# Attention outputs of layers 1 to 3 transposed on VectorE instead of TensorE; first-layer gating on GpSimd and negated maxima on ScalarE, with new instruction orders

### What does this kernel compute?

```python
def attend(q, k, v):                       # every layer, S and X
    s = einsum("qd,kd->qk", q, k) / sqrt(16)
    # layer 0, X only: softmax over the 16 largest scores of a row alone
    return softmax(s) @ v
x = x + gate * (attend(...) @ w_out + b_out)          # S, X
# MLP of layer 0:  (silu(h @ w_a + b_a) * (h @ w_b + b_b)) @ w_m2 + b_m2     "gating"
# MLP of layers 1 to 3:  gelu(h @ w1 + b1) @ w2 + b2
```

### Which lines change?

In layers 1 to 3 the steps `o`, `out_turn`, `out_back` and `ot` are gone. VectorE transposes the output bank in squares of 32x32 into an SBUF buffer (`sq`), divides by the row sums and transposes the result in squares again, into one of two buffers `oT`. The output of a head is placed so that the squares come out in order. The bias of the values is added when they are copied (`ve`). In layer 0 the product of the MLP's halves (`um`) goes from VectorE to GpSimd, with a second bias-and-copy on ScalarE; the negated maximum of the top-k step goes from VectorE to ScalarE. The early chunks of the modulation each have a row buffer of their own. The lists of all engines are new, and have eight spans where there were six.

```diff
-SPANS = (1, PAIRS, 2 * PAIRS, 3 * PAIRS, N - 2)
+SPANS = (1, PAIRS - 1, PAIRS, 2 * PAIRS, 3 * PAIRS - 1, 3 * PAIRS, N - 2)
 ORDER = {
...
+def squared(l):
+    return l > 0
...
+    if kind in ("o", "out_turn", "out_back", "ot"):
+        return not squared(l)
+    if kind == "sq":
+        return squared(l)
...
+                elif kind == "um":          # GpSimd
+                    wait(pool, "ua", g, M, i)
...
+                    nc.gpsimd.tensor_tensor(hid[:, i, :], act_a[:, i % 2, :], act_b[:, i % 2, :], ALU.mult).then_inc(s["um"], 1)
...
+                    nc.scalar.activation(negm[:, r, :], top[:, r % 2, :, 0], ACT.Copy, scale=-SCALE).then_inc(s_negm, 1)
...
                         nc.scalar.activation(act_a[:, i % 2, :], src[:, 0:2 * T], cfg["act"],
-                                             bias=biasT[:, col + i:col + i + 1]).then_inc(s["ua"], 1)
+                                             bias=biasT[:, col + i:col + i + 1])
+                        nc.scalar.activation(act_b[:, i % 2, :], src[:, 2 * T:4 * T], ACT.Identity,
+                                             bias=biasT[:, col + FC + i:col + FC + i + 1]).then_inc(s["ua"], 1)
...
-                nc.vector.tensor_scalar(negm[:, r, :], top[:, 0, :, 0], -SCALE, None, ALU.mult)
...
+                        if biased:
+                            ins = nc.vector.tensor_tensor(vaug[:, a, q, :, 0:D], values,
+                                                          bv[:, a, :].rearrange("p (h d) -> p h d", h=H), ALU.add)
+                        else:
+                            ins = nc.vector.tensor_copy(vaug[:, a, q, :, 0:D], values)
...
+                elif kind == "sq":
+                    wait(dve, "V", g, a, i)
+                    if NTH["sq", g, a, i] > 1:
+                        dve.wait_ge(s["on"], NTH["on", g, a, i] - 1)
+                    nc.vector.transpose(squares, work_bank(("V", g, a, i))[:, :]).then_inc(s["sq"], 1)
+                elif kind == "on" and squared(l):
+                    wait(dve, "sq", g, a, i)
+                    rows_free(dve, g, a, i)
+                    by_head = squares.rearrange("p (h x) -> p h x", x=DP)
+                    link(nc.vector.reciprocal(rsum[:, :], by_head[:, :, D]))
+
+                    link(nc.vector.tensor_tensor(
+                        normed.rearrange("p (n e d) -> p e n d", e=2, d=D),
+                        squares.rearrange("p (e n x) -> p e n x", e=2, x=DP)[:, :, :, 0:D],
+                        rsum[:, :].rearrange("p (e n) -> p e n", e=2).unsqueeze(3).to_broadcast([P, 2, H // 2, D]), ALU.mult))
+                    nc.vector.transpose(oT[:, UNIT_NO[g, a, i] % 2, :, :].rearrange("p c t -> p (c t)"), normed).then_inc(s["on"], 1)
...
-                elif kind == "um":
-                    wait(dve, "ua", g, M, i)
-                    if i == 0 and g > 0:
-                        wait(dve, "down", g - 1, M, 1)
-                    col = BROW[l] + B_F + FC + i
-                    nc.vector.scalar_tensor_tensor(hid[:, i, :], work_bank(("up", g, M, i))[:, 2 * T:4 * T],
-                                                   biasT[:, col:col + 1], act_a[:, i % 2, :],
-                                                   ALU.add, ALU.mult).then_inc(s["um"], 1)
...
-                    wait(pe, "ot", g, a, i)
+                    wait(pe, "on" if squared(l) else "ot", g, a, i)
```

More of the change, by code:

```diff
@@ new lines @@
+        """t.X5-1 t.X6-1 q.X0+0 t.X7-1 mch.M6+0 S.X0+0 V.X1-1 mtn.M5+0 t.S0+1 out_turn.X1-1 v.X0+0 grp.M4+0
+        out_back.X1-1 grp.M0+1 t.S1+1 out_proj.X1-1 t.S2+1 t.S3+1 x_turn.S0+2 ctx_turn.X0+1 down.M1-2
+        x_turn.M0-1 V.S0+1 t.X0+0 grp.M1+1 out_turn.S0+1 up.M0-1 t.X1+0 up.M1-1 S.S1+1 up.M2-1 t.X2+0 up.M3-1
+        t.X3+0 mtn.M6+0 up.M4-1 V.X0+0 S.X1+0 t.S4+1 t.S5+1 t.S7+1 t.S6+1 out_turn.X0+0 q.S0+2 out_back.S0+1
+        mch.M5+1 V.S1+1 out_back.X0+0 k.S0+2 out_turn.S1+1 out_proj.S0+1 up.M5-1 grp.M2+1 up.M6-1 out_back.S1+1
@@ new lines @@
+        up.M7-1 t.X4+0 out_proj.S1+1 out_proj.X0+0 grp.M3+1 v.S0+2 down.M0-1 S.S0+2 x_turn.X0+1 k.X0+1""",
+        """t.X5-1 t.X6-1 q.X0+0 t.X7-1 S.X0+0 V.X1-1 out_turn.X1-1 t.S0+1 out_back.X1-1 x_turn.S0+2 out_proj.X1-1
+        v.X0+0 t.S1+1 t.S2+1 down.M1-2 t.S3+1 t.X0+0 x_turn.M0-1 V.S0+1 t.X1+0 k.S0+2 up.M0-1 S.S1+1 t.X2+0
+        up.M1-1 up.M2-1 t.X3+0 up.M3-1 S.X1+0 t.S4+1 V.X0+0 t.S5+1 t.S6+1 t.S7+1 out_turn.X0+0 up.M4-1 V.S1+1
+        out_back.X0+0 q.S0+2 t.X4+0 out_proj.S0+1 up.M5-1 up.M6-1 up.M7-1 out_proj.S1+1 S.S0+2 out_proj.X0+0
@@ new lines @@
+        down.M0-1""",
+        """t.X5-1 t.X6-1 t.X7-1 S.S0+1 ctx_turn.X0+0 x_turn.X0+0 V.X1-1 t.S0+1 k.X0+0 q.X0+0 out_turn.X1-1 v.S0+1
+        t.S1+1 out_back.X1-1 t.S2+1 S.X0+0 out_proj.X1-1 t.S3+1 x_turn.S0+2 v.X0+0 down.M1-2 t.X0+0 x_turn.M0-1
+        V.S0+1 S.S1+1 t.X2+0 t.X1+0 up.M0-1 up.M1-1 up.M2-1 t.X3+0 up.M3-1 up.M4-1 V.X0+0 S.X1+0 t.S5+1 t.S4+1
+        q.S0+2 t.S6+1 t.S7+1 t.X4+0 out_proj.S0+1 V.S1+1 k.S0+2 up.M5-1 up.M6-1 up.M7-1 out_proj.X0+0
+        out_proj.S1+1 down.M0-1""",
@@ new lines @@
+        """t.X5-1 t.X6-1 t.X7-1 S.S0+1 x_turn.X0+0 V.X1-1 t.S0+1 k.X0+0 q.X0+0 v.S0+1 t.S1+1 t.S2+1 S.X0+0
+        out_proj.X1-1 t.S3+1 x_turn.S0+2 v.X0+0 down.M1-2 t.X0+0 x_turn.M0-1 V.S0+1 S.S1+1 t.X2+0 t.X1+0 up.M0-1
+        up.M1-1 up.M2-1 t.X3+0 up.M3-1 V.X0+0 S.X1+0 t.S5+1 t.S4+1 q.S0+2 t.S6+1 t.S7+1 t.X4+0 out_proj.S0+1
+        V.S1+1 k.S0+2 out_proj.X0+0 out_proj.S1+1 down.M0-1""",
+        """t.X5-1 down.M1-2 t.X6-1 t.X7-1 S.S0+1 V.X1-1 x_turn.X0+0 k.X0+0 out_proj.X1-1 x_turn.S0+2 v.S0+1 t.S0+1
@@ new lines @@
+        t.S1+1 x_turn.M0-1 q.X0+0 up.M0-1 up.M1-1 up.M2-1 up.M3-1 S.X0+0 down.M0-1 t.S2+1 t.S3+1""",
+        """t.X0-1 V.S0+0 t.X1-1 t.X2-1 S.S1+0 v.X0-1 q.S0+1 out_proj.S0+0 t.X3-1 t.S4+0 t.S5+0 k.S0+1 V.X0-1 S.X1-1
+        t.S6+0 t.S7+0 up.M2-2 up.M3-2 V.S1+0 t.X4-1 k.X0+0 t.X5-1 v.S0+1 t.X6-1 out_proj.S1+0 t.X7-1
+        out_proj.X0-1 V.X1-1 down.M0-2 x_turn.X0+0 S.S0+1 out_proj.X1-1 q.X0+0 t.S0+1 x_turn.S0+2 t.S1+1
+        down.M1-2 t.S3+1 x_turn.M0-1 t.S2+1 S.X0+0 up.M0-1 up.M1-1""",
+        """out_proj.X1-3 V.S1-1 v.S0+0 up.M1-4 up.M2-4 t.X4-2 t.X5-2 out_proj.S1-1 t.X6-2 out_proj.X0-2 S.S0+0
@@ L92 @@
+        t.X7-2 x_turn.X0-1 up.M3-4 q.X0-1 V.X1-2 t.S0+0 t.S2+0 x_turn.M0-3 down.M0-4 S.X0-1 t.S1+0 t.S3+0
+        down.M1-4 t.X1-1 t.X0-1 V.S0+0 S.S1+0 q.S0+5 v.X0-1 t.X2-1 k.S0+2 t.X3-1 k.X0+0 out_proj.S0+0 up.M0-3
+        t.S4+0 V.X0-1 S.X1-1 t.S5+0 t.S6+0 t.S7+0""",
     ),
     "act": (
-        """norm.X0+0 h.X0+0 e.S0+1 qe.X0+0 e.S1+1 me.M2+3 ch.X0+1 xe.X0+0 me.M5+0 xe.X1+0 e.S2+1 xe.X2+0 e.S3+1
-        me.M6+0 h.S0+2 xe.X3+0 e.X0+0 o.S0+1 e.X1+0 e.X2+0 ke.S0+2 qe.S0+2 norm.S0+3 e.X3+0 me.M0+8 e.S4+1
@@ new lines @@
+        e.S7+1 ke.S0+2 o.S1+1 me.M6+0 xe.X5+0 norm.S0+3 ot.X0+0 xe.X6+0 ot.S1+1 e.X4+0 xe.X7+0 ke.X0+1 norm.X0+1
+        me.M4+2 me.M5+1 h.X0+1""",
+        """e.X5-1 e.X6-1 qe.X0+0 e.X7-1 o.X1-1 xe.X0+0 me.M5+0 e.S0+1 go.M4+0 ot.X1-1 e.S1+1 go.M0+1 e.S2+1 xe.X1+0
+        e.S3+1 h.S0+2 norm.M0-1 ch.X0+1 h.M0-1 o.S0+1 xe.X2+0 e.X0+0 go.M1+1 xe.X3+0 e.X1+0 ua.M0-1 ua.M1-1
+        norm.S0+3 e.X2+0 ua.M2-1 e.X3+0 ua.M3-1 me.M6+0 ua.M4-1 o.X0+0 e.S4+1 e.S5+1 e.S6+1 e.S7+1 xe.X4+0
+        qe.S0+2 ot.S0+1 o.S1+1 ot.X0+0 xe.X5+0 ke.S0+2 ua.M5-1 go.M2+1 ot.S1+1 ua.M6-1 ua.M7-1 e.X4+0 xe.X6+0
@@ new lines @@
+        xe.X7+0 go.M3+1 norm.X0+1 h.X0+1 ke.X0+1""",
+        """qe.X0+0 e.X5-1 e.X6-1 e.X7-1 o.X1-1 xe.X0+0 ot.X1-1 e.S0+1 h.S0+2 e.S1+1 e.S2+1 xe.X1+0 norm.M0-1 e.S3+1
+        xe.X2+0 e.X0+0 h.M0-1 e.X1+0 xe.X3+0 ke.S0+2 ua.M0-1 e.X2+0 ua.M1-1 ua.M2-1 e.X3+0 ua.M3-1 e.S4+1
+        xe.X4+0 e.S5+1 o.X0+0 e.S6+1 e.S7+1 xe.X5+0 ua.M4-1 ot.X0+0 xe.X6+0 qe.S0+2 e.X4+0 xe.X7+0""",
+        """ua.M5-2 ua.M6-2 ua.M7-2 norm.C0+0 e.X5-1 e.X6-1 norm.X0+0 e.X7-1 h.X0+0 ch.X0+0 e.S0+1 o.X1-1 ke.X0+0
+        qe.X0+0 e.S1+1 ot.X1-1 norm.S0+2 e.S2+1 h.S0+2 e.S3+1 norm.M0-1 h.M0-1 e.X0+0 e.X1+0 e.X2+0 ua.M0-1
@@ new lines @@
+        ua.M1-1 e.X3+0 ua.M2-1 ua.M3-1 ua.M4-1 e.S4+1 e.S5+1 qe.S0+2 e.S6+1 e.S7+1 e.X4+0 ke.S0+2""",
+        """e.X5-1 e.X6-1 norm.X0+0 e.X7-1 h.X0+0 e.S0+1 ke.X0+0 qe.X0+0 e.S1+1 norm.S0+2 e.S2+1 h.S0+2 e.S3+1
+        norm.M0-1 h.M0-1 e.X0+0 e.X1+0 e.X2+0 ua.M0-1 ua.M1-1 e.X3+0 ua.M2-1 ua.M3-1 e.S4+1 e.S5+1 qe.S0+2
+        e.S6+1 e.S7+1 e.X4+0 ke.S0+2""",
+        """e.X5-1 km.S0+1 e.X6-1 e.X7-1 norm.X0+0 h.X0+0 norm.S0+2 ke.X0+0 h.S0+2 norm.M0-1 e.S0+1 h.M0-1 qe.X0+0
+        e.S1+1 ua.M0-1 ua.M1-1 ua.M2-1 ua.M3-1 e.S2+1 e.S3+1""",
@@ new lines @@
+        """e.X0-1 e.X1-1 e.X2-1 qe.S0+1 e.X3-1 e.S4+0 e.S5+0 ke.S0+1 norm.S0+2 e.S6+0 e.S7+0 ua.M2-2 ua.M3-2 e.X4-1
+        ke.X0+0 e.X5-1 km.S0+1 e.X6-1 e.X7-1 norm.X0+0 h.X0+0 qe.X0+0 km.X0+0 e.S0+1 e.S1+1 h.S0+2 norm.M0-1
+        h.M0-1 e.S2+1 e.S3+1 ua.M0-1 ua.M1-1""",
+        """e.S0+0 km.X0-1 e.S1+0 h.M0-3 e.S2+0 e.S3+0 e.X0-1 e.X1-1 qe.S0+1 e.X2-1 e.X3-1 ke.S0+2 ua.M0-3 e.S4+0
```

(103 more changed lines are left out.)

173 lines of the change are left out of this document (63 added, 110 removed), and 4 rows, old and new, of the table ORDER.

### Where does the old version spend its time?

The page is one execution under the profiler, slowest core; times in us unless marked ns, Lnnn a source line. Parts: engine busy times, 40 slices in busy tenths (PEclk is TensorE's granted clock), DMA queues, the critical chain, the costliest instruction groups (busy, mean ns, idle before and its releaser), DMA issues.

```text
span 1749.0 us, 39705 instructions
## 1 busy us (share of the span) xinstructions
PE 1674.0 (96%) x13963; PEld 1380.5 (79%) x13963; DVE 1297.9 (74%) x3810; ACT 1222.1 (70%) x2648; POOL 531.8 (30%) x724
## 2 busy tenths in 40 slices
PE   5789999999998999999999999999999999999998
PEld 2557778778876888888888888888888888888876
DVE  2788999999998667666666666666677887777862
ACT  2557777878776777677777776766666777777663
POOL 1344555555546222211222222221112222222110
PEclk9989999999999999999999999999999999999999
DMA  8200111221110020000101110000100010000000
GB/s 300 85 22 21 58 33 54 74 76 61 44 44 22 17 67 19 20 13 19 34 25 35 53 43 19 13 19 14 31 25 26 16 56 13 13 13 7 8 13 13
DMA packets 54777, 67.41 MB, mean 39 GB/s; under 512 B 3644, under 2 KB 45880, under 8 KB 54312
## 3 DMA queue, kind: packets, MB, share of 16 engines
q1 hardware_dynamic: 54432, 64.85, 11.7%
q10 hardware_dynamic: 152, 0.04, 0.0%
HBM read 56.27 MB, written 8.60 MB: 37 GB/s over the span
## 4 chain that ended last, share of the span: by engine, by line
PE 79%; DVE 12%; issue 4%; ACT 3%; SPq 1%; DMA 0%; POOL 0%; ACTq 0%; DVEq 0%; POOLq 0%
PE bank L1316 14%; PE bank L1276 11%; PE bank L1245 11%; PE bank L1327 10%; PE bank L1265 7%; PE bank L1242 6%; PE bank L1286 6%; PE bank L1306 5%; PE bank L1175 2%; DVE arena L1008 2%; PE bank L1293 2%; DVE arena L1021 2%; DVE top L1004 2%; DVE top L1018 2%; PE bank L1298 1%
## 5 line engine op out<-in xcount | busy, mean ns | idle before, releaser
L1095 DVE TENSOR_REDUCE mx<-bank 128x4 f32<-128x512 f32 x448 | 305.3, 682 | 110.0 <-PE bank L1265 110.0
L930 ACT ACTIVATE arena<-bank 128x512 f32<-128x512 f32 x448 | 253.6, 601 | 109.7 <-PE bank L1276 98.2
L1099 DVE TENSOR_TENSOR arena<-bank,mx 128x512 f32<-128x512 f32 x448 | 309.9, 692 | 16.5 <-PE bank L1276 1.2
L1316 PE MATMUL bank<-arena,wm 128*128 128x256 f32 x1280 | 302.1, 381 | 0.2 <-ACT arena L827 0.2
L1276 PE MATMUL bank<-const,arena 128*128 128x128 f32 x2048 | 290.5, 277 | 6.0 <-DVE xr L1033 1.8
L1276 PEld LDWEIGHTS bank<-const,arena 128*128 128x128 f32 x2048 | 235.2, 142 | 58.3 <-issue 35.3
L1316 PEld LDWEIGHTS bank<-arena,wm 128*128 128x128 f32 x1280 | 233.6, 190 | 32.9 <-issue 5.7
L1245 PE MATMUL bank<-arena,wa 128*128 128x256 f32 x1024 | 246.3, 384 | 1.5 <-ACT arena L827 1.3
L708 POOL TENSOR_TENSOR vare<-mv,const 128x2 f32<-128x2 f32 x104 | 20.3, 195 | 727.2 <-DVE mv L1060 727.2
L1327 PE MATMUL bank<-wm,arena 128*128 128x256 f32 x1024 | 232.1, 380 | 5.9 <-ACT arena L896 4.7
L1327 PEld LDWEIGHTS bank<-wm,arena 128*128 128x128 f32 x1024 | 191.0, 190 | 31.9 <-ACT arena L896 5.9
(11 more groups left out here) (88 smaller groups left out, 2436.9 us busy)
## 6 DMA issues: line engine op xcount, KB each, us to landing
arena<-mods_dram SPq DMA_DIRECT2D x56, 256.0 KB, 3.2
arena<-in_ctx_dram SPq DMA_DIRECT2D x16, 256.0 KB, 2.8
arena<-cT_dram SPq DMA_DIRECT2D x16, 256.0 KB, 2.6
wm<-in_L_xcond_w_ada_dram SPq DMA_DIRECT2D x4, 512.0 KB, 6.1
xr<-in_x_dram SPq DMA_DIRECT2D x8, 256.0 KB, 7.8
wm<-in_L_xcond_w_m_dram SPq DMA_DIRECT2D x1, 2048.0 KB, 7.5
cT_dram<-arena SPq DMA_DIRECT2D x8, 256.0 KB, 2.0
wa_dram<-arena SPq DMA_DIRECT2D x8, 256.0 KB, 2.9
```

The lines of the kernel that those rows point to most:

```text
L930: nc.scalar.activation(p, src[:, :], ACT.Exp, scale=SCALE).then_inc(s["e"], 1)
L1095: link(nc.vector.tensor_reduce(mx[:, r, :], sc, AX.X, ALU.max))
L1099: nc.vector.tensor_tensor(prob[:, r, :, :], sc, mx[:, r, :].unsqueeze(2).to_broadcast([P, HG, T]), ALU.subtract).then_inc(s["c"], 1)
L1316: ins = mm(dst[:, q * 2 * T:(q + 1) * 2 * T], w1[:, c, col:col + P], hT[:, M, c, :, :].rearrange("p s t -> p (s t)"), start=c == 0, stop=c ...
```

### What were the times without the change?

| | |
|---|---|
| median of 3 runs | 1752.35 us |
| profiled execution, its own time | 1751.21 us |
| its span in the trace | 1749.0 us |
| TensorE (PE) busy | 1674.0 us, 96% |
| VectorE (DVE) busy | 1297.9 us, 74% |
| ScalarE (ACT) busy | 1222.1 us, 70% |
| GpSimd (POOL) busy | 531.8 us, 30% |
| granted TensorE clock, mean | 0.99 |

### What was expected?

TensorE was taken to set the pace behind layer 0. 102 us for the turns less 5 and 10 us of waits leaves 87; plus 8 in layer 0 is 95 us, so 1657, put as 1660 us, between 1638 and 1688.

### Did it help?

New time over old: 0.9725, so faster.

The changed kernel takes 1702.95 us (median of four runs, 1702.14 to 1703.86) against 1751.98 us for the kernel before in the same series. The ratio is 0.9725, 95% interval 0.9708 to 0.9742: 49 us faster, where 92 us were forecast. The profiled execution took 1702.14 us, and its span in the trace is 1700.0 us.

What follows compares the result with a forecast made beforehand.

Steps and rivals of the forecast that it cites:

- What bounds the kernel: Behind layer 0: TensorE, busy 199.19 and 199.91 of 200 us, sets the pace; what leaves it leaves the end.
- What the turns cost: Layers 1 to 3: removing both turns from 96 of 128 units takes 102 us off TensorE, three quarters of 136.1.
- What comes back as waits: 5 us lost in layer 3, where VectorE and TensorE are both full, and 10 us for waits opening elsewhere.
- Layer 0: Layer 0: VectorE loses 29.7 us of gating and 17.8 us of negated maxima; 8 us won, start included.
- The way to a slower time: 96 units: TensorE waits 1.3 us each for VectorE's chain of about 1.9 us, ending at 1775 us; slower 0.03.

### Why was the prediction wrong?

**The main cause of the outcome.** The kernel is 49 us faster because TensorE, which set the pace behind layer 0, is rid of 576 turns and is busy for 65.2 us less (1674.0 to 1608.8), while the new lists give back only 16.2 us of that as idle time (75.0 to 91.2 us). Filling idle time cannot account for it: from the end of layer 0's seventh pair on, TensorE idled for only 14.5 us in the kernel before, and the changed kernel is 39.2 us quicker over that part, with 59.1 us less of busy time on TensorE. The forecast was 1660 us, 92 us faster; the 1702.95 us lie above its range of 1638 to 1688 us.

**What bounds the kernel: right.** The prediction said that TensorE sets the pace behind layer 0, so that what leaves TensorE leaves the end. With each turn issued twice on TensorE and nothing else changed, the kernel took 1801.46 us for 1752.23 us. In the changed kernel a pair of layer 1 takes 45.7 us for 48.7, and one of layer 2 45.6 us for 48.3.

**What the turns cost: this step failed.** The prediction took the busy time of the two groups of turns, 78.4 and 51.0 us, added 6.7 us of idle time and took three quarters: 102 us, of which 97 are busy time. A group's busy time holds the tail of its last matmul, which the next group overlaps. Four turns show 0.60 us in the timeline, yet the next group starts 0.44 us after them; two show 0.38 us and hold TensorE for 0.22 us. That is 0.66 us for a unit where nothing waits, 63 us for 96 units; on the mean of all groups from pair 8 on, waits included, it is 0.78 us, 75 us for 96. TensorE's busy time fell by 65.2 us, while the two groups' own fell by 95.9 us. Doubling the turns puts an added turn at 85 ns (49.2 us for 576), where the prediction counted 177 ns for each that goes; some of the added ones filled a wait. The Trainium skill (TensorE: Matmul & The Clock Gate, "Back-to-back issue gap") gives some 81 ns for each matmul of 128 columns in a sustained stream; by that figure the 576 turns are worth an estimated 47 us. The 49.2 us of the doubled kernel is close to it, but the turns in the timeline start 109 ns apart (0.44 us for four), and the measurement decides. Of the 43 us by which the forecast missed, at least 37 us (102 less 65.2) are this term.

**What comes back as waits: right in kind, low in size.** The prediction set aside 15 us, 5 for layer 3 and 10 elsewhere. From pair 19 on (pairs counted from 0, eight to a layer) TensorE idles for 21.1 us more (8.0 at the boundary of layers 2 and 3, 3.8 in the steady part of layer 3, 9.3 in the drain), and for 4.9 us less ahead of that. The reason was said to be that VectorE fills up in layer 3. It does (216.21 us of 232.80), but that costs little. With the new transposes cut to 32 columns in layer 3 the kernel took 1700.27 us for 1702.95, and with 51.1 us less of subtractions on VectorE there it took 1698.27 us. At the boundary the longest waits are for the normalised input from ScalarE (4.2 us) and for VectorE's subtractions (2.5 us); in the drain VectorE's subtractions and last addition come first (7.7 us). Behind two of the waits, of 2.64 and 1.74 us, the granted clock was 0.63 and 0.55 for some 3 us each, and the matmuls there took some 3 us more. Whether other lists would have saved the 17 us of the boundary and the drain was not tried; it stays open.

**The collision in layer 3: not foreseen.** Part of the steady part's loss is one instruction in each pair: the last addition of the rotation of queries and keys on VectorE takes 1.70 us instead of 0.69 when it meets a 1.27 us addition on GpSimd, and the scores wait 0.74 us for it. With GpSimd's addition cut to two columns the pair took 46.1 us for 46.7, and the kernel 2.3 us less. With VectorE's subtractions cut the two additions no longer met in the steady pairs, and these took 46.1 us as well; with the transposes cut they still met, and the pairs stayed at 46.7 us.

**Layer 0: near in size, the reason not shown.** The prediction counted 8 us from work taken off VectorE and from the start. The changed kernel is ahead by 9.8 us at the end of the seventh pair, but only 3.8 us of that are idle time that is gone. The other 6.0 us are busy time of TensorE, for nearly as many matmuls (4029 for 4033) at a granted clock of 0.98 for 0.97, which the prediction did not count. So that the 9.8 us are near the 8 us is partly luck. With the parts of layer 0 alone in the old lists the kernel took 1752.02 us for 1751.9 us: 10.3 us won at the start were lost again later in the layer, with VectorE less busy all the while. What the moved work is worth depends on the lists.

**The way to a slower time.** The prediction named VectorE's chain between a unit's output and its projection, in a list that also feeds the scores, with TensorE waiting for it, and 1775 us. The squares put alone into the old lists took 1809.08 us: TensorE idled for 169.0 us instead of 75.0. The longest of its waits in layer 2 was 3.6 us once in each pair, for the normalised input and not for the projection. It goes back to VectorE's list: there the square transpose stood ahead of the statistics of the next input, and VectorE idled for 2.4 us waiting for TensorE before it could take either. So VectorE's list was the weak place, by the order of its steps more than by the length of the chain. In the changed kernel's lists the order is another. What those lists would bring without the squares was not tried.

**The sum again.** Forecast: 102 for the turns, less 15 for waits, plus 8 for layer 0, is 95 us, put down as 92. Measured, with the end of layer 0's seventh pair as the border: 59.1 us less of TensorE's busy time behind it, less 19.9 us of added idle time, plus the 9.8 us won before it, is 49.0 us. Of the 46 us between the sums 43 us are the price of the turns and 5 us the waits, and layer 0 gave 2 us more than forecast.

### What carries over to other kernels?

Price what is taken off a pipelined TensorE by the distance from its start to the start of the next group, and not by the group's busy time: small groups of two or four turns show 1.4 to 1.7 times what they cost (0.60 for 0.44 us, 0.38 for 0.22 us). Take the mean over all groups and not one clean example (0.78 us and not 0.66 us for a unit here), since some groups are followed by a wait. Where every engine runs a fixed list, a step that moves from one engine to another is worth what the lists make of it: the same removal made this kernel 49 us faster in new lists and 57 us slower in one placement in the old ones, where the longest waits in layer 2 followed a transpose written ahead of another step. Look for the loss at the boundaries of stages and in the drain, where the mix of work changes, and test whether the full engine there is the one that holds the others back before believing it.

### What did the runs show of the hardware?

- A square transpose on VectorE takes 711 ns for 128x512 from a bank and 445 ns for 128x256 within SBUF, so half the columns take more than half the time; the shuffle of 128x512 takes 731 ns.
- Turns of 128x128 in 32-bit floats start 109 ns apart on TensorE in a group of four (0.44 us to the next group), while one of them shows 273 ns in the trace.
- An addition with two SBUF inputs on VectorE that started 0.12 us after one on GpSimd took 1.70 us: it ended 0.55 us after GpSimd's (1461.74 and 1461.19 us), as if most of it had run only then. The Trainium skill (SBUF — State Buffer, "SBUF: two separate sides") says that the pair of ports which VectorE and GpSimd share is held by one instruction for its whole length, while the other waits; the trace agrees with its 0.55 us, less than the 0.69 us that the addition takes alone.
- Idle time on TensorE can cost twice. In the drain of the changed kernel, where the granted clock is 0.92 over 1573 to 1593 us, eight matmuls that follow a wait of 1.74 us took 3.44 us, and the same eight take 1.89 us elsewhere: the lower of the two levels, 1.2 GHz instead of 2.4, for most of it (the granted clock is 0.55 over 1589.3 to 1592.7 us). The same is seen behind a wait of 2.64 us at the boundary of layers 2 and 3: the granted clock is 0.63 over 1309 to 1312 us, and sixteen matmuls of the scores take 2.01 us instead of 1.15. Behind a wait of 1.77 us at 1296 us it stayed at 1.00. Before the wait in the drain TensorE had already stood idle for 1.18 and 0.81 us:

```profile
1583.08 0.66 PE L1370 MATMUL bank<-const,arena 128*128 128x128 f32 x4 [1.18 <-DVE arena L1171]
1583.57 1.03 PE L1401 MATMUL bank<-wa,oT 128*128 128x256 f32 x4
1585.41 1.15 PE L1359 MATMUL bank<-arena 32*128 32x256 f32 x16 [0.81 <-DVE arena L1184]
...
1589.32 3.44 PE L1339 MATMUL bank<-arena,wa 128*128 128x256 f32 x8 [1.74 <-ACT arena L903]
```
